# Attention stage of a vision tower: entering and leaving tiles set apart from the loop over pairs, and the weight split in five pieces

## The edit

- `ENTER` puts all six groups ahead of the first pair. The two first groups have the experts' sums added at the end of the experts stage (`ADDED`, `parts`); the other four are loaded into `zin`, now a part of `oh` and `ol`.
- `LEAVE` puts all 18 tiles behind the last pair, three to a step. `oh` and `ol` hold all tokens. The projection writes the bank `pq` instead of `po`.
- The split rows of entering and leaving tiles share `gsh` and `gsl`, now of six tiles, and the order of the functions within a step changes on each engine.
- The attention weights are split in five pieces, one at each of five blocks of the experts stage.

```diff
--- before.py
+++ after.py
@@ -820,6 +821,7 @@
     n2 = nm * D
+    parts = [slice(c * NT // 3, (c + 1) * NT // 3) for c in range(3)] if regroup is None else [slice(0, 3 * ADDED)]
     token = (1, P) if regroup is None else (NT, 1)
@@ -912,10 +914,8 @@
                 sp.wait_ge(h_back, 16)
-            else:
-                for c in range(3):
-                    part = slice(c * NT // 3, (c + 1) * NT // 3)
-                    sp.dma_start(z[:, part], sums[0:2 * T, :].rearrange("(t p a) c -> p t a c", p=P, a=2)[:, part]).then_inc(sums_in[c], 16)
+            for c, part in enumerate(parts):
+                sp.dma_start(z[:, part], sums[0:2 * T, :].rearrange("(t p a) c -> p t a c", p=P, a=2)[:, part]).then_inc(sums_in[c], 16)
@@ -990,8 +990,8 @@
             def spare_turn(n, u, q):
-                if later is not None and type(n) is int and n == NB - 5:
-                    later["scalar"](act, spare)
+                if later is not None and type(n) is int and NB - 7 <= n < NB - 2:
+                    later["scalar"](act, spare, n - NB + 7)
@@ -1111,15 +1111,15 @@
             def spare_turn(n, u, q):
-                if later is not None and type(n) is int and n == NB - 5:
-                    later["vector"](dve, spare)
+                if later is not None and type(n) is int and NB - 7 <= n < NB - 2:
+                    later["vector"](dve, spare, n - NB + 7)
...
             pipelined(dve, NB, R, (3, rows_lo), (2, gate_of(NS)), (1, hidden_lo_of(NS)), (0, share), (0, spare_turn))
-            for c in range(3 if regroup is None else 0):
+            for c, part in enumerate(parts):
                 dve.wait_ge(sums_in[c], 16)
-                part = slice(c * NT // 3, (c + 1) * NT // 3)
-
-                ch.link(nc.vector.scalar_tensor_tensor(h[:, part, :], h[:, part, :], 2.0, z[:, part, 0, :], ALU.mult, ALU.add))
+                if c == 0 and regroup is not None:
+                    dve.wait_ge(h_back, 16)
+                ch.link(nc.vector.scalar_tensor_tensor(h[:, part, :], h[:, part, :], 2.0 if regroup is None else 1.0, z[:, part, 0, :], ALU.mult, ALU.add))
                 ch.link(TT(h[:, part, :], h[:, part, :], z[:, part, 1, :], ALU.add))
@@ -1229,24 +1229,29 @@
-        def hi(act, spare):
+        half = 3 * INNER // 2
+
+        def pieces(spare):
             a, b, o = parts(spare)
+            cut = lambda x, k: x[:, k * half:(k + 1) * half]
+            return ([(cut(a, k), cut(self.wqh, k), cut(self.wql, k), slice(0, P)) for k in range(2)]
+                    + [(cut(b, k), cut(self.wqb, k), cut(self.wqb, k), slice(DB, P)) for k in range(2)] + [(o, self.woh, self.wol, slice(0, P))])
+
+        def hi(act, spare, k):
+            src, to, _, _ = pieces(spare)[k]
             act.wait_ge(w_in, 32)
-            nc.scalar.activation(self.wqh, a, ACT.Copy, scale=WS)
-            nc.scalar.activation(self.wqb, b, ACT.Copy, scale=WS)
-            nc.scalar.activation(self.woh, o, ACT.Copy, scale=WS).then_inc(w_hi, 1)
-
-        def lo(dve, spare):
-            a, b, o = parts(spare)
-            dve.wait_ge(small_in, 96)
-            nc.vector.tensor_copy(self.mask[:], masks(spare))
-            nc.vector.reciprocal(self.isc[:], self.isc[:]).then_inc(isc_inv, 1)
-            dve.wait_ge(isc_inv, 1)
-            nc.vector.tensor_scalar(self.isc[:], self.isc[:], 1.0 / WS, None, ALU.mult)
-            dve.wait_ge(w_hi, 1)
-            nc.vector.scalar_tensor_tensor(self.wql, a, WS, self.wqh, ALU.mult, ALU.subtract)
-            nc.vector.scalar_tensor_tensor(self.wqb[DB:P], b[DB:P], WS, self.wqb[DB:P], ALU.mult, ALU.subtract)
-            nc.vector.scalar_tensor_tensor(self.wol, o, WS, self.woh, ALU.mult, ALU.subtract)
+            nc.scalar.activation(to, src, ACT.Copy, scale=WS).then_inc(w_hi, 1)
+
+        def lo(dve, spare, k):
+            if k == 0:
+                dve.wait_ge(small_in, 96)
+                nc.vector.tensor_copy(self.mask[:], masks(spare))
+                nc.vector.reciprocal(self.isc[:], self.isc[:]).then_inc(isc_inv, 1)
+                dve.wait_ge(isc_inv, 1)
+                nc.vector.tensor_scalar(self.isc[:], self.isc[:], 1.0 / WS, None, ALU.mult)
+            src, hi_part, to, at = pieces(spare)[k]
+            dve.wait_ge(w_hi, k + 1)
+            nc.vector.scalar_tensor_tensor(to[at], src[at], WS, hi_part[at], ALU.mult, ALU.subtract)
@@ -1263,8 +1268,7 @@
         mask, isc, fold, bout, gb = w.mask, w.isc, w.fold, w.bout, w.gb
-        RT = NT // 2
-        oh, ol = sb("oh", [P, NM, RT * P], F16), sb("ol", [P, NM, RT * P], F16)
+        oh, ol = sb("oh", [P, NM, T], F16), sb("ol", [P, NM, T], F16)
         xgh, xgl = (xx[:, i].rearrange("p c t q -> p c (t q)") for i in range(2))
@@ -1279,18 +1283,19 @@
         TG = 3
-        zin = [sb(f"zin{u}", [P, TG, 2, D]) for u in range(2)]
+        zin = [o[:, NM - 1].bitcast(F32).rearrange("p (t a c) -> p t a c", t=TG, a=2) for o in (oh, ol)]
         st, mv = sb("st", [P, NT, 6]), sb("mv", [P, NT, 2])
...
         mhalf = sb("mhalf", [P, 1])
-        gsh, gsl = sb("gsh", [P, TG, 2 * P], F16), sb("gsl", [P, TG, 2 * P], F16)
-        esh, esl = sb("esh", [P, 2, 2 * P], F16), sb("esl", [P, 2, 2 * P], F16)
+        gsh, gsl = sb("gsh", [P, 2 * TG, 2 * P], F16), sb("gsl", [P, 2 * TG, 2 * P], F16)
...
         po = pst("po", [P, 512])
+
+        pp = pq[:, 0:D]
@@ -1313,13 +1318,13 @@
-        ENTER = (-15, -12, -8, 1, 5, 9)
-        LEAVE = [-(-P * (t + 1) // PAIR) for t in range(NT)]
+        ENTER = (-12, -10, -8, -7, -6, -5)
+        LEAVE = tuple(PAIRS + t // 3 for t in range(NT))
         LAST = LEAVE[-1] + 4
-        turns = sorted([(ENTER[t // TG] + 3 + t % TG, 0, t) for t in range(NT)] + [(LEAVE[t] + 3, 1, t) for t in range(NT)])
-        turn_no = {(kind, t): n for n, (_, kind, t) in enumerate(turns)}
-        EARLY = 3 * TG
-        early = (po[:], pt[:, 1], pss[:, 1], pv[:, 1])
+        SLOTS = 3
+        assert all(P * (t + 1) <= PAIR * LEAVE[t] for t in range(NT))
+        place_of = lambda t: t - LEAVE.index(LEAVE[t])
+        early = (po[:], pt[:, 1], pv[:, 1])
...
@@ -1430,7 +1426,7 @@
                         pe.wait_ge(v_lo, n + 1)
-                        pe.wait_ge(x_out, max(EARLY, sum(i < n for i, _, _ in turns)))
+                        pe.wait_ge(x_out, NT + sum(i + 3 < n - 1 for i in LEAVE))
                     xs = [x[:, :, n * PAIR:(n + 1) * PAIR] for x in (xgh, xgl)]
@@ -1451,8 +1447,6 @@
                 pe.wait_ge(o_lo, n + 1)
-                if n >= LEAVE[0]:
-                    pe.wait_ge(p_out, sum(i <= n for i in LEAVE))
                 for hd in range(H1):
@@ -1460,40 +1454,40 @@
-            def turn_rows(t, n, sh, sl):
-                if n >= EARLY:
-                    pe.wait_ge(x_out, n)
-                    pe.wait_ge(v_lo, min(turns[n][0] + 1, PAIRS) + 1)
-                elif n >= len(early):
-                    pe.wait_ge(x_out, n - len(early) + 1)
+            def turn_rows(n):
                 to = turned_in(n)
-                for i, s in enumerate((sh, sl)):
+                for i, s in enumerate((gsh, gsl)):
                     for m in range(2):
-                        ins = nc.tensor.transpose(to[:, i, m * P:(m + 1) * P], s[:, m * P:(m + 1) * P], ident16[:])
+                        ins = nc.tensor.transpose(to[:, i, m * P:(m + 1) * P], s[:, n % (2 * TG), m * P:(m + 1) * P], ident16[:])
                 ins.then_inc(x_turned, 1)
...
-            def turn_in(t, n):
-                if t % TG == 0:
-                    pe.wait_ge(g_lo, t // TG + 1)
-                turn_rows(t, n, gsh[:, t % TG], gsl[:, t % TG])
+            def turn_in(k):
+                pe.wait_ge(g_lo, k + 1)
+                for t in range(k * TG, (k + 1) * TG):
+                    if t >= len(early):
+                        pe.wait_ge(x_out, t - len(early) + 1)
+                    turn_rows(t)
...
                 pe.wait_ge(e_lo, t + 1)
-                turn_rows(t, turn_no[1, t], esh[:, t % 2], esl[:, t % 2])
+                pe.wait_ge(x_out, NT + t)
+                pe.wait_ge(v_lo, min(LEAVE[t] + 3 + 1, PAIRS - 1) + 2)
+                turn_rows(NT + t)
...
             def project(t):
-                last = LEAVE[t] - 1
+                last = -(-P * (t + 1) // PAIR) - 1
                 pe.wait_ge(o_hi, last + 1)
                 pe.wait_ge(o_lo, last + 2)
+                pe.wait_ge(pq_out, PAIRS // GP * USES + 1)
                 pe.wait_ge(p_out, t)
-                at = slice(t % RT * P, (t % RT + 1) * P)
+                at = slice(t * P, (t + 1) * P)
                 for k, (a, b) in enumerate(((oh, woh), (ol, woh), (oh, wol))):
                     for m in range(NM):
-                        ins = nc.tensor.matmul(po[:, 0:D], a[:, m, at], b[:, m * D:(m + 1) * D], start=(k == m == 0), stop=(k == 2 and m == NM - 1))
+                        ins = nc.tensor.matmul(pp, a[:, m, at], b[:, m * D:(m + 1) * D], start=(k == m == 0), stop=(k == 2 and m == NM - 1))
```

(89 more changed lines are left out.)

## The program it belongs to

```python
h = _layernorm(h + _L0_attn_ref(h, ...))
h = _layernorm(h + _L0_ffn_ref(h, ...))    # shared expert + top 2 of 8 experts
h = _layernorm(h + _L1_attn_ref(h, ...))
h = _layernorm(h + _L1_ffn_ref(h, ...))    # itself begins with a layernorm with gamma, beta

def _L1_attn_ref(x, w_qkv, w_out, b_out, scale):
    q, k, v = jnp.split(x @ w_qkv.T, 3, axis=-1)        # each to (b, 12, n, 64)
    q = q * jax.lax.rsqrt(jnp.linalg.norm(q, axis=1, keepdims=True) + EPS)
    k = k * jax.lax.rsqrt(jnp.linalg.norm(k, axis=1, keepdims=True) + EPS)
    dots = jnp.einsum('bhid,bhjd->bhij', q, k)
    scores = jax.nn.softmax(dots / scale[:, None, None], axis=-1)
    out = jnp.einsum('bhij,bhjd->bhid', scores, v)
    return out.transpose(0, 2, 1, 3).reshape(b, n, h * dh) @ w_out.T + b_out
```

## Baseline

| what | us |
|---|---|
| time, median of 2 runs (lowest to highest) | 1381.28 (1378.49 to 1384.06) |
| profiled execution: its own time | 1382.2 |
| profiled execution: span of the trace | 1380.4 |
| first and last mixing of a pair (PE at_po<-at_ph,at_vh L1459) begin at | 654.3 and 1052.6 |
| busy over the span: PE, DVE, ACT, POOL | 940.6 (68%), 795.2 (58%), 570.5 (41%), 523.1 (38%) |
| PE busy in 25 us windows from 654 to 1053, summed | 282 of 399 |
| mean granted TensorE clock over the span | 0.813 of full |

### One profiled run, no edit

How to read it: one execution, slowest core, us unless ns; L and a number is a source line. 1 busy time by engine, 2 the same in 40 slices (tenths; PEclk the granted TensorE clock), 3 DMA queues, 4 the chain that set the end, 5 groups by cost and what they waited for, 6 DMA issues and landing times. The chain is left out here.

```text
span 1380.4 us, 25388 instructions
## 1 busy us (share of the span) xinstructions
PE 940.6 (68%) x8625; PEld 670.8 (49%) x8626; DVE 795.2 (58%) x1389; ACT 570.5 (41%) x1028; POOL 523.1 (38%) x495
## 2 busy tenths in 40 slices
PE   7966557278799997257777767677664005999990
PEld 6853333245456665134555545455543003777770
DVE  6959686757544555334976666775852641333335
ACT  2551100535333334065655556566532332444430
POOL 0132247454012221245656556556433282222221
PEclk9985579579899999666968879888766556999995
DMA  8405000326452221200500000000000461121214
GB/s 223 144 6 133 11 1 4 119 82 230 158 149 59 59 56 44 67 31 1 136 7 2 1 1 1 2 2 1 1 1 1 166 233 56 52 55 52 55 41 160
DMA packets 61659, 89.87 MB, mean 65 GB/s; under 512 B 19054, under 2 KB 53330, under 8 KB 59146
## 3 DMA queue, kind: packets, MB, share of 16 engines
q1 hardware_dynamic: 53712, 73.11, 17.9%
q0 software_dynamic: 7584, 15.62, 3.2%
q10 hardware_dynamic: 281, 0.04, 0.0%
HBM read 60.65 MB, written 27.69 MB: 64 GB/s over the span
## 5 line engine op out<-in xcount | busy, mean ns | idle before, releaser
L937 POOL DMA_INDIRECT sums<-f_ys,f_xb x86 | 82.3, 957 | 350.7 <-DVE f_ys L1109 330.7
L1099 DVE TENSOR_TENSOR f_gl<-f_pt,f_gh 128x512 f16<-128x512 f32 (+1 forms) x104 | 82.8, 796 | 119.4 <-ACT f_gh L987 119.4
L1163 PE MATMUL f_py<-f_w,f_gh 128*128 (+1 forms) x1004 | 118.6, 247 | 6.7 <-DVE h L1104 4.7
L931 POOL DMA_INDIRECT slots<-f_xr,f_pos x72 | 78.7, 1093 | 62.6 <-DVEq L1071 41.3
L1093 DVE SCALAR_TENSOR_TENSOR f_g<-f_ph,f_act 128x512 f32<-128x512 f32 x61 | 42.1, 689 | 100.2 <-ACT f_act L976 100.2
L1698 POOL TENSOR_TENSOR at_qsl<-at_qs,at_qsh 128x864 f16<-128x864 f32 x32 | 58.3, 1821 | 96.1 <-ACT at_qsh L1531 66.0
L1163 PEld LDWEIGHTS f_py<-f_w,f_gh 128*128 128x128 f16 x1004 | 88.1, 98 | 10.0 <-DVE f_gl L1099 4.9
L976 ACT ACTIVATE f_act<-f_ph 128x512 f32<-128x512 f32 x61 | 36.4, 597 | 130.7 <-PE f_ph L87 130.3
L1620 DVE SCALAR_TENSOR_TENSOR at_vl<-at_pv,at_vh 72x768 f16<-72x768 f32 x32 | 30.1, 939 | 100.7 <-ACT at_vh L1536 100.7
L1174 PE MATMUL f_pt<-ident,f_g 128*128 128x128 f32 x502 | 72.1, 273 | 12.2 <-DVE f_gl L1099 12.2
L1702 POOL TENSOR_TENSOR at_sm<-at_sm,at_rs 72x864 f32<-72x864 f32 x32 | 54.6, 1708 | 63.6 <-DVE at_rs L1627 63.6
(11 more groups left out here) (401 smaller groups left out, 2966.1 us busy)
## 6 DMA issues: line engine op xcount, KB each, us to landing
room<-in_f_w SPq DMA_DIRECT2D x9, 1408.0 KB, 7.2
room<-in_f_w SPq DMA_DIRECT2D x8, 1344.0 KB, 7.1
pp_x<-in_x SPq DMA_DIRECT2D x18, 480.0 KB, 3.5
f_xb<-slots SPq DMA_DIRECT2D x86, 96.0 KB, 1.9
slots<-fill SPq DMA_DIRECT2D x10, 679.0 KB, 11.1
pp_wl<-in_tok_w SPq DMA_DIRECT2D x5, 720.0 KB, 14.6
at_zin<-sums SPq DMA_DIRECT2D x6, 576.0 KB, 4.0
f_xr<-sums SPq DMA_DIRECT2D x3, 1152.0 KB, 8.3
```

The lines of the kernel that those rows point to most:

```text
L931: nc.gpsimd.indirect_dma_start(out=slots, out_offset=bass.IndirectOffsetOnAxis(ap=pos[:, a, t:t + 1], axis=0), in_=xr[:, a, t, :], in_offs ...
L937: nc.gpsimd.indirect_dma_start(out=sums, out_offset=bass.IndirectOffsetOnAxis(ap=xb[u][:, ROW + DB - 1:ROW + DB].bitcast(I32), axis=0), in ...
L1099: TT(gl[:, u % 2], pt[:].rearrange("p (m q) -> p m q", m=nm), gh[:, u % 2], ALU.subtract).then_inc(gl_done, 1)
L1163: ins = nc.tensor.matmul(py[:, 0:D], a[:, v, k, :], w[:, e, o + k * D:o + (k + 1) * D], start=(j == 0 and k == 0), stop=(j == 2 and k == n ...
```

## Timing with the edit

Change in run time: -4.9%.

The changed kernel took 1313.21 us (median of 2 runs, 1312.08 to 1314.34) against 1381.28 us: a ratio of 0.9507, 95% interval 0.9418 to 0.9597, so 68 us less. Its profiled span is 1312.3 us.

The account below looks back on a forecast made before the run. No engine was taken as full in the attention loop; chained waits lengthened its pairs, with VectorE's work coming to the front afterwards. Loop -80, tail +66, entering +8, pieces -7 gave -13 us, so 1368 us, range 1335 to 1400 us.

Parts of the forecast that it names:

- the loop's term: Attention stage, the loop of 32 pairs: it loses 80 us once the leaving tiles are out of it.
- I take 10 us a pair: Attention loop: a pair falls from 12.4 to 10 us, with VectorE's own work some 7.5 us of it.
- 2.5 us a tile, some 40 us: Attention loop, TensorE: estimated work of projections and turns of 15 to 17 leaving tiles, which goes from the loop.
- the 107 us that waits and work came to: Attention loop, TensorE: 67 us of waits and some 40 us of work go, not all expected back.
- All 67 us go: Attention loop: TensorE's waits of 37.5 us before turning leaving rows, 21.3 before mixing, 8.4 before turning entering rows all vanish.
- The tail, 78 us against 12, plus 66: Behind the last pair: six steps of three tiles at 10.5 us and 15 us of drain, 66 us more.
- Entering groups, plus 8 ahead of the first pair: Before the loop: three more groups entering there cost some 8 us, since two groups come already added.
- The pieces, minus 7: Experts stage: splitting the weights in five pieces puts TensorE's 8.0 us wait for VectorE's row split into slack, 7 us less.
- The strongest way to the other side: Loop and tail: pairs stay at 11.5 us, tail steps take 13 us at half clock; +53 us, 1434 us; slower by over 2%: 0.12.

## Afterwards

### Why the prediction was wrong

The main cause: the kernel got 68 us faster since the leaving tiles no longer stand between the pairs. Put back inside the loop, with their old order and bank and with all else as changed, they brought the time from 1313.2 to 1369.3 us. Much of what they cost there was the order of the hand-overs. With the same instructions in the kernel before, turning the leaving rows one step later took 34 us off, and adding the projection out ahead of the values 16 us more, down to 1329.9 us (44.7 us of these 50 in the loop). Stand-ins for the tiles' work (instructions much like theirs on every engine, for which no other engine waits) lengthened the changed loop from 270.0 to 319.4 us, the tiles themselves to 380.8 us. By this measure they cost somewhat more waiting than work; it is a rough one, since the stand-ins also slowed the pairs' own instructions and TensorE's granted clock was 0.88 with them and 0.79 with the tiles.

- The measured 1313.2 us lie below the range of 1335 to 1400 us. The step that failed is the size of the loop's term, "I take 10 us a pair". The loop was forecast to lose 80 us and lost 128.3 us: 270.0 us for 32 pairs is 8.4 us. With this term right and the others as forecast the sum is 1320 us. Two sizes were off. The work that leaves TensorE was put at 2.5 us a tile, some 40 us; the projections and turns of the leaving tiles were 62.3 us there, and TensorE's busy time in the loop fell by 62.5 us. And from the 107 us that waits and work came to, 27 were taken off for VectorE. The bound behind that was right, 7.5 us of VectorE's work for a pair (235.4 us busy, 7.4 us a pair). What was wrong was the 2.5 us of waiting laid on top, for which nothing was read; VectorE's waits in the new loop sum to 30.9 us, 1.0 us a pair.
- "All 67 us go": they went. In the new loop TensorE waits for no entering or leaving row, and 2.0 us in all for the mixing's bank; its idle time fell by 65.8 us.
- The tail, 78 us against 12, plus 66: it is 66.4 us against 14.7, plus 51.7. A step of three tiles took 7.3 us and not 10.5 (44 us from the first projection to the last over six steps), the drain 22 us and not 15, with GpSimd busy for 18.0 of them. The single bank of the projection did cost a wait for each tile, but a small one: TensorE stood 8.2 us in 15 waits for the add, and a tile was projected every 2.2 us. GpSimd's power, gain and bias also ran faster there (719, 590 and 588 ns) than between the pairs (908, 789 and 741).
- Entering groups, plus 8 ahead of the first pair: the first mixing starts 19.9 us later for them, paid back by 18.5 us in the loop. The forecast kept this gain in the loop's term and sized the cost too low; taken together, entering ahead is worth nothing that can be measured (1369.3 against 1370.5 us).
- The pieces, minus 7: with them alone the kernel took 9.2 us less. TensorE's one wait of 8.0 us went, as said.
- The strongest way to the other side, pairs of 11.5 us and tail steps of 13 us at half the clock, did not come. Up to the last projection the tail was granted 0.95 of full; only the drain fell to 0.59.

Of the 68 us, by these runs, 9.2 are the pieces, about 1 (within the spread) the entering groups, and 56 the leaving tiles; the rest of 2 us is within the spread of two runs. Open is how the 56 us divide among the place of the leaving tiles, the order of the functions within a step and the bank of the projection, since the changed kernel moves all three. An estimate bears on it: the two reorderings (1329.9 us) and the five pieces (9.2 us less) would add up to some 1321 us with every tile still leaving inside the loop, 8 us above the changed kernel. That kernel was not run.

### What to carry to other kernels

When a side task is woven into a pipelined loop, write down for each engine which hand-over ends its step and which one begins it; where the end of one engine's step is what the next engine waits for first, the step is a ring, and one step of slack or an earlier place in the order can be worth more than work saved (here 50 us of 1380 for moving three calls). To size the gain of taking such a task out, add up on one engine both the waits and the work that go, with the work read from the task's own rows: here 66 and 62 us on TensorE, 90 and 39 us on VectorE, the same 128 us. Only part of this can be read before the change, since no row says which waits will stay. The floor is the work that is left on the busiest engine; here the loop came within about 1 us a pair of it, while an allowance of 2.5 us that no row supported took 27 us off the forecast gain. Then weigh the gain against what the task costs where nothing hides it: here 51.7 us came back of 128.3.

### What the runs showed of the hardware

TensorE's matmuls of a projection (128x192) took 327 ns on average in the loop of before, where the granted clock was 0.81, and 253 ns in the tail after, where it was 0.95 up to the last projection. Moved out of the loop, the same 18 matmuls of a tile went from 3.0 to 2.1 us of busy time.

VectorE slowed while GpSimd worked beside it. In the changed kernel three VectorE instructions of 192 columns took 0.96 us from 571.14 and 3.33 us from 574.41, when GpSimd's split of a group and its add of the bias ran. The timelines of VectorE and of GpSimd:

```profile
571.14 0.96 DVE L1652 TENSOR_SCALAR h<-h,at_mv,at_rstd 128x192 f32<-128x192 f32 x3 [1.08 <-POOL at_rstd L1704]
...
574.41 3.33 DVE L1652 TENSOR_SCALAR h<-h,at_mv,at_rstd 128x192 f32<-128x192 f32 x3 [0.97 <-POOL at_rstd L1704]
577.66 0.75 DVE L1638 TENSOR_TENSOR h<-h,at_oh 128x576 f32<-128x576 f32 x1
```

```profile
574.34 1.28 POOL L1709 TENSOR_TENSOR at_gsl<-h,at_gsh 128x576 f16<-128x576 f32 x1
575.57 0.57 POOL L1710 TENSOR_TENSOR at_gsl<-h,at_gsh 128x192 f16<-128x192 f32 x1
576.22 1.40 POOL L1712 TENSOR_TENSOR h<-h,room 128x576 f32<-128x576 f32 x1
```

The last of the three ends at 577.7, GpSimd's last one at 577.6. The Trainium skill, page "SBUF — State Buffer", section "SBUF: two separate sides", says that VectorE and GpSimd share a pair of ports under an exclusive lock: a VectorE instruction needs it in a two-port mode, or with two inputs in SBUF against a GpSimd instruction that reads SBUF; the one that starts first holds it for the whole instruction, and the other one blocks fully. The trace agrees in kind: GpSimd started first, at 574.34, and the three took 3.33 us against 0.96 us; in which mode they ran, no run here shows. The slowing went the other way too: with 102 instructions of 192 columns added to VectorE's program in the loop, GpSimd's sums of squares took 1071 ns each instead of 792. VectorE's slowing may be part of why six groups ahead of the first pair cost 19.9 us and not 8; no run measured that.
